# Unread TensorE matmuls at the edges of every stage and beside the mixtures' first router

### Which function is being tuned?

```python
def reference(x, adj, ...):
    x = x + _L0_gnn_ref(_layernorm(x, axis=-1), adj, ...)   # two graph convolutions with relu
    x = x + _L0_ffn_ref(_layernorm(x, axis=-1), ...)        # mixture of 8 experts, best 2, relu
    x = x + _L1_gnn_ref(_layernorm(x, axis=-1), adj, ...)   # masked graph attention
    x = x + _L1_ffn_ref(_layernorm(x, axis=-1), ...)        # mixture of 8 experts, best 2, gelu
    x = x + _L2_gnn_ref(_layernorm(x, axis=-1), adj, ...)   # 8 Euler steps of a graph diffusion
    x = x + _L2_ffn_ref(_layernorm(x, axis=-1), ...)        # LSTM over 512 steps, then prefix sums
    x = x + _L3_gnn_ref(_layernorm(x, axis=-1), adj, ...)   # two graph convolutions, window LSTMs
    x = x + _L3_ffn_ref(_layernorm(x, axis=-1), ...)        # causal attention, then a gated mixture
    return x
```

### What does the change do?

A helper `warm` issues full float32 matmuls of 128 x 128 by 128 x 512 with no wait; nothing reads what they write. Each of the nine stages gets some ahead of its first TensorE work, and all but the LSTM two behind its last. In a mixture, one more stands between the first batch's transposes and its router's logits, and seven behind these logits. The LSTM has none at its end.

```diff
+def warm(pe, res, bank, times):
+    for _ in range(times):
+        pe.matmul(bank[:, :], res["ident"][:, :], res["tri"][:, :], start=True, stop=True)
...
 # graph convolution
             def _(pe):
+                warm(pe, res, bank[7], 3)
...
                 run_front_and_main(pe, front, main)
+                warm(pe, res, bank[7], 2)
...
 # the three mixtures
             def _(pe):
+                warm(pe, res, H[0], 5)
...
                 def front(b, q):
                     fr.tensor(pe, b, q)
+                    warm(pe, res, H[0], 1)
                     ro.tensor_logits(pe, fr, b, q)
+                    warm(pe, res, H[0], 7)
                     if biases:
                         ro.tensor_turn(pe, b, q)
...
                 run_front_and_main(pe, front, main)
+                warm(pe, res, H[0], 2)
...
 # graph attention
+                warm(pe, res, bank[7], 5)
...
                 run_front_and_main(pe, front, main)
+                warm(pe, res, bank[7], 2)
...
 # diffusion
+                warm(pe, res, ZT, 3)
...
                 run_front_and_main(pe, front, main)
+                warm(pe, res, ZT, 2)
...
 # LSTM
+                warm(pe, res, bank[0], 6)
...
 # window LSTMs
+                warm(pe, res, G[0][0], 5)
...
                 run_pairs(pe, front, main)
+                warm(pe, res, G[0][0], 2)
...
 # attention
+                warm(pe, res, S[0], 5)
...
                 run(pe, front, main)
+                warm(pe, res, S[0], 2)
```

### Where does the old version spend its time?

How to read it: one execution, slowest core, us unless ns; L and a number is a source line. 1 busy time by engine, 2 the same in 40 slices (tenths; PEclk the granted TensorE clock), 3 DMA queues, 4 the chain that set the end, 5 groups by cost and what they waited for, 6 DMA issues and landing times. The chain is left out here.

```text
span 4550.2 us, 82234 instructions
## 1 busy us (share of the span) xinstructions
PE 4196.1 (92%) x27879; PEld 3473.1 (76%) x27879; DVE 2355.1 (52%) x9019; ACT 1970.7 (43%) x6195; POOL 308.4 (7%) x513
## 2 busy tenths in 40 slices
PE   8899998878899999999999889998777699999999
PEld 5588885556668889999999756676444488888888
DVE  3355546867743334444444345555555555555555
ACT  1144443444422235555555435556566533333332
POOL 1000000011100000000000000000222100000000
PEclk9999999999999999999999779999899899999999
DMA  5000000000000000000000000000000000000000
GB/s 160 0 1 0 0 1 0 0 1 0 0 1 0 0 1 2 2 1 2 2 1 2 1 1 0 0 0 1 1 0 0 1 6 5 5 5 3 4 5 8
DMA packets 31663, 25.00 MB, mean 5 GB/s; under 512 B 4250, under 2 KB 28882, under 8 KB 30932
## 3 DMA queue, kind: packets, MB, share of 16 engines
q1 hardware_dynamic: 30052, 20.94, 1.5%
q10 hardware_dynamic: 1392, 1.38, 0.1%
HBM read 18.12 MB, written 4.19 MB: 5 GB/s over the span
## 5 line engine op out<-in xcount | busy, mean ns | idle before, releaser
L706 PEld LDWEIGHTS psum<-r_L_W,m_hF 128*128 128x128 f32 (+1 forms) x6144 | 762.9, 191 | 110.5 <-issue 46.6
L706 PE MATMUL psum<-r_L_W,m_hF 128*128 128x128 f32 (+1 forms) x6144 | 774.1, 276 | 12.3 <-ACT m_hF L767 12.3
L1684 PE MATMUL psum<-l_hz,r_W_hhT 128*128 128x16 f32 (+2 forms) x4096 | 585.6, 278 | 7.5 <-DVE l_hz L1899 7.4
L1684 PEld LDWEIGHTS psum<-l_hz,r_W_hhT 128*128 128x128 f32 x4096 | 525.9, 194 | 15.6 <-DVE l_hz L1899 12.1
L762 ACT ACTIVATE m_gate<-psum 128x512 f32<-128x512 f32 (+1 forms) x384 | 229.3, 597 | 619.8 <-PE psum L193 618.3
L865 DVE SCALAR_TENSOR_TENSOR m_acc<-psum,m_c,m_acc 128x128 f32<-128x128 f32 x1344 | 378.6, 345 | 176.3 <-PE psum L706 168.9
L193 PE MATMUL psum<-m_z_high,m_W_high 128*128 128x512 f32 (+1 forms) x1024 | 437.9, 428 | 30.0 <-DVE m_W_low L833 15.1
L811 DVE TENSOR_TENSOR m_hF<-psum,m_gate 128x512 f32<-128x512 f32 (+1 forms) x384 | 262.5, 689 | 388.4 <-ACT m_gate L762 385.0
L193 PE MATMUL psum<-m_z_high,m_W_low 128*128 128x512 f32 (+1 forms) x1024 | 405.6, 396 | 0.0
L193 PE MATMUL psum<-m_z_low,m_W_high 128*128 128x512 f32 (+1 forms) x1024 | 405.4, 396 | 0.0
L767 ACT ACTIVATE m_hF<-psum,r_L_b 128x512 f32<-128x512 f32 x384 | 252.2, 687 | 333.8 <-PE psum L193 213.7
(11 more groups left out here) (337 smaller groups left out, 7189.6 us busy)
## 6 DMA issues: line engine op xcount, KB each, us to landing
r_X<-in_x SPq DMA_DIRECT2D x16, 256.0 KB, 4.3
out_x<-r_X SPq DMA_DIRECT2D x16, 256.0 KB, 2.2
r_L_W<-in_L_w1T SPq DMA_DIRECT2D x1, 1364.0 KB
r_L_W<-in_L_w3T SPq DMA_DIRECT2D x1, 1364.0 KB
r_adj_t<-in_adj_t ACTq DMA_DIRECT2D x1, 1024.0 KB, 6.3
r_L_W<-in_L_w2T SPq DMA_DIRECT2D x8, 128.0 KB
r_WihT<-in_WihT SPq DMA_DIRECT2D x1, 1024.0 KB
r_WhhT<-in_WhhT SPq DMA_DIRECT2D x1, 1024.0 KB
```

Of the source, the lines that this page charges most:

```text
L706: ins = pe.matmul(Y[e % 2][:, t * P:(t + 1) * P], hF[e % 2 * C + j][0:size, t * P:(t + 1) * P], w["W2"][0:size, e, j, :], start=(j == 0), ...
L1684: return pe.matmul(gate(par, n, c0, c0 + wide), res["W_hhT"][:, ORDER[n] * D:(ORDER[n] + 1) * D], hz[:, t % 2, h0:h0 + wide], start=False, ...
```

### How long did it take before?

| what | value |
|---|---|
| median of 3 runs | 4553.38 us (4551.76 to 4555.18) |
| profiled execution, its own time | 4552.11 us |
| span of the profile | 4550.2 us |
| mean granted TensorE clock | 0.97 of full speed |
| TensorE matmul busy | 4196.1 us (92%) |
| TensorE weight load busy | 3473.1 us (76%) |
| VectorE busy | 2355.1 us (52%) |
| ScalarE busy | 1970.7 us (43%) |
| GpSimd busy | 308.4 us (7%) |

### Faster or slower?

Change in run time: -0.19%.

| what | before | after |
|---|---|---|
| median (17 runs each, compared together) | 4553.37 us (4551.76 to 4558.31) | 4545.08 us (4542.38 to 4547.03) |
| span of the profile | 4550.2 us | 4543.2 us |
| mean granted TensorE clock | 0.970 | 0.981 |
| TensorE matmul busy | 4196.1 us | 4250.5 us |
| VectorE, ScalarE, GpSimd busy | 2355.1, 1970.7, 308.4 us | 2354.9, 1972.6, 308.4 us |

The ratio is 0.9981 with a 95% interval of 0.9975 to 0.9988: 8.3 us faster. TensorE got 54 us more work and the program became shorter; the other engines did the same work.

The account below looks back on a forecast made before the run. The prediction saw the possible gain only in the first batches behind barriers, where TensorE idles on the norm chain and drops to 1.2 GHz. Gains of 12.5 us less 4.5 us for late barriers gave -8 us: 4545 us, range 4532 to 4556.

Parts of the forecast that it names:

- attention term: Attention's first batch: a clock that held would save up to 8 us; taken as 5 us because gaps may lower it again.
- Bound and mechanism: First batch behind each barrier: TensorE idles on the norm chain and drops to 1.2 GHz; unread matmuls fit into the wait.
- Graph attention: Graph attention stage: loses 6.5 us at half speed and as much ahead of it; gain taken as 3 us.
- the first mixture: First mixture stage: its weight split leaves room for the seven matmuls; gain about 1.5 us.
- the last mixture: Last mixture: 7.1 us of matmuls end well inside the 12.01 us wait, the clock falls again, little is won.
- The barriers that come late: Stage ends: two matmuls delay the barrier by about 1.3 us in some stages, 4 to 5 us in all.
- the gaps: Attention's first batch: TensorE's gaps of 0.78 us between projections may let the clock fall again.
- The term's base: Attention: of some 24 us at half speed behind its first transposes, TensorE is busy for some 16.
- all other stages together: Stages without a term of their own: together they give about 3 us.

### Why the predicted total came true although its attention term did not

**What decides.** The kernel became 8.3 us faster (ratio 0.9981, interval 0.9975 to 0.9988) mainly because the first batches of the first mixture, the graph attention and the second mixture ran at a granted clock of 1.00 (2.4 GHz) where it had fallen to half of that. The first four stages together lost 8.1 us in the profiled execution, of which the graph attention 3.6; in two more traces with the same change in these stages they lost 6.3 and 6.5. In the graph attention the chain from the first transposes to the scores' end went from 12.25 to 7.97 us, with each 512-column matmul at 1.12 us instead of 2.07. That it is the clock, by way of TensorE's busy time, was shown by the same number of matmuls with 8 columns instead of 512: ratio 1.0000 (0.9991 to 1.0009), clock about as low as before. The change made in the first four stages alone gave 0.9985 (0.9976 to 0.9994).

**Bound and mechanism held in three stages.** The prediction had TensorE fall to half clock while it waits for the norm behind each barrier, and expected the unread matmuls to fit into that wait. In the graph attention five of them took 4.53 us and the first transposes followed them at once; the two mixtures ahead of and behind it ran at full clock too. In the attention the matmuls fitted as well, but the clock fell behind them.

**Terms that held.** Graph attention was put at 3 us and gave 3.6; the first mixture at 1.5 and gave 1.9 with a barrier already 0.5 us late in it. Little was expected of the last mixture, since the router's matmuls end well before its weight split; a wait of 5.89 us was left there and its first matmul took 0.76 us against 0.77. The barriers that come late, because the two matmuls at a stage's end outlast its other work, were put at 4 to 5 us: VectorE's idle time between two stages grew by 0.5, 0.3, 1.0, 1.0 and 1.0 us behind the first and second mixture, diffusion, window LSTMs and attention, 3.8 us together, and not at all behind the graph convolution and graph attention, where VectorE's own last work outlasts the two matmuls.

**The step that failed: attention, put at 5 us.** Its stage took 0.42 us more, of which 1.0 is the late barrier behind it. From VectorE's first work to TensorE's first scores its front took 21.03 us instead of 21.36, so it won about a third of a microsecond. The prediction took a clock that holds for most of the prologue and named the gaps as a risk, but did not price VectorE's order of work. The first projection did run at full clock (1.12 us instead of 2.08), yet VectorE was then in the norm of the next batch and read it 1.2 us later; TensorE idled 1.88 us, the clock fell, and the next projection took 2.08 us again. That this one gap brought the clock down is not shown: without the matmuls at the stages' ends it fell one step earlier, in the first projection, which then took 1.34 us. With unread matmuls in these gaps too, the window read 1.00 throughout, the stage took 418.31 us instead of 422.07, the front up to the first scores 18.02 us, and the whole ratio was 0.9972 (0.9961 to 0.9982). So a clock that is held to the end was worth 3.8 us more here; the rest stays with VectorE. The term's base was also misread: of the 25 us at half speed behind the first transposes TensorE was busy for 20.4, not for some 16.

**What made up for it: luck in part.** In the profiled executions the program became 7.0 us shorter (8.3 by the medians), 8.1 in the first four stages less 1.0 in the last five. Late barriers set apart, the graph attention gave 0.6 us more than its term, the first mixture 0.9 more, and all other stages together 4.2 instead of about 3; the late barriers cost 0.7 less. That is 3.5 us against the 4.5 us that attention's front fell short of its 5. Several small misses to one side covered one large miss to the other. The size of these small ones is not firm: 1.2 us of them are the graph convolution, which gained nothing in the two other traces.

**The parts need one another.** Without the matmuls at the ends the kernel kept little (0.9994, 0.9985 to 1.0003): in the graph attention the clock fell as the beginning's matmuls started, these took 6.23 us instead of 4.53, and the first transposes came 2.15 us behind their data. Without those at the beginnings it became slower than before the change (1.0013, 1.0004 to 1.0022): the routers' seven then run partly at half clock, take 8.90 us instead of 6.25, and hold up the second mixture by 2.9 us, and the late barriers still cost their 3.8 us. Without the routers' eight it was 0.9988 (0.9979 to 0.9997), which does not tell a loss from none; but the first expert of the first mixture was back at 0.63 us a matmul instead of 0.39.

**Why so much clock gave so little time.** By the mean granted clock, half speed covered (1 - 0.970) x 2 x 4550.2 = 273 us before and (1 - 0.981) x 2 x 4543.2 = 173 us after: 100 us less for 8.3 us of time. TensorE was at work in only about 38 of these 100 us, by its records in the two traces, and a matmul gives time back only where the next step waits for it; how much of the 38 us lay so was not measured. The Trainium skill, page "TensorE: Matmul & The Clock Gate", section "Terms", puts the penalty of a low clock at the time spent there times the missing share of the clock. An estimate by that page would be 50 us. The measurement differs, and decides: 8.3 us; the rule comes out six times too high here, as it would hold if TensorE were busy and waited for all the while.

**Left open.** What the matmuls in the LSTM, the window LSTMs and the last mixture do was not settled: those stages moved by up to 1.7 us between traces even where they were unchanged. That about the last 90 us of the LSTM run at half clock, before and after (0.50 in every window from 2570 to 2645 us), was not touched by any run.

### What carries over to other kernels?

Price a low clock by the matmuls that lie on the chain while it is low, not by the length of the low stretch. A bridge of unread matmuls has to begin before the clock falls and to last until dense work begins; half of it can cost more than none (1.0013 without the beginnings), since it then runs partly at half clock ahead of the work that it was to help. Where it stands beside another engine's chain, look whether it outlasts that chain: the routers' seven outlasted the second mixture's choice of experts by 1.3 us. Ask at each gap what the engine on the other side does when TensorE becomes faster: where it is busy with the next batch, the gap only grows.

### What did the runs show of the hardware that was not expected?

The granted clock fell in the attention's prologue although no idle stretch of TensorE behind the added matmuls was longer than 1.88 us; there were others of 1.59 and 0.78 us between short pieces of work. It read 1.00 from 3182 to 3184 us, 0.59 from 3184 to 3186 and 0.50 from 3186 to 3190. Without the matmuls at the ends it had fallen already in the first projection (0.78 from 3181 to 3183), with 1.59 and 0.78 us ahead of it. With the gaps filled it read 1.00 throughout.

Behind the first mixture it fell in the run without the matmuls at the ends, where TensorE waited 2.06 us at the barrier behind dense work (0.93 from 675 to 700 us); with the two matmuls and 0.86 us of idle behind them it stayed at 1.00.
